# Low parts of the gelu rows in pairs of chunks, with four gelu buffers, in an expert feed-forward

### What does this kernel compute?

```python
def balanced_assignment(scores):
    T, E = scores.shape
    C = T // E
    taken = jnp.zeros((T,), dtype=bool)
    parts = []
    for e in range(E):
        s = jnp.where(taken, -jnp.inf, scores[:, e])
        _, idx = jax.lax.top_k(s, C)
        parts.append(idx)
        taken = taken.at[idx].set(True)
    return jnp.concatenate(parts)
...
routed = feat[sort_by_expert].reshape(E, C, D)          # E=8, C=1024, D=256
h = layer_norm(routed, ln_g, ln_b)
h = jax.nn.gelu(jnp.einsum('ecd,edf->ecf', h, w1) + b1[:, None, :])   # F=1024
h = jnp.einsum('ecf,efd->ecd', h, w2) + b2[:, None, :]
out = routed + h
```

### Which lines change?

VectorE leaves out `low_h` of the even chunks and makes the low parts of a pair of chunks in one instruction at the place of the odd one. `hf` has four buffers; `hlo_ready` counts pairs, and the three waits on it count so too. No order is changed.

```diff
-        hf = sb("hf", [P, 2, MT])
+        hf = sb("hf", [P, 4, MT])
@@ ScalarE
-                wait_after(ac, S.hlo_ready, g - 1)
-                ac.activation(hf[:, f % 2, :], banks[f % 2][:, :], ACT.Gelu_apprx_tanh, bias=b1s[:, e % 2, f:f + 1]
+                wait_after(ac, S.hlo_ready, g // 2 - 1)
+                ac.activation(hf[:, f % 4, :], banks[f % 2][:, :], ACT.Gelu_apprx_tanh, bias=b1s[:, e % 2, f:f + 1]
                               ).then_inc(S.gelu_done, 1)
...
-                ac.activation(hhi[:, f, :], hf[:, f % 2, :], ACT.Copy).then_inc(S.hhi_ready, 1)
+                ac.activation(hhi[:, f, :], hf[:, f % 4, :], ACT.Copy).then_inc(S.hhi_ready, 1)
@@ VectorE
             def low_h(e, kb, f):
+                if f % 2 == 0:
+                    return
                 ve.wait_ge(S.hhi_ready, FC * (2 * e + kb) + f + 1)
-                ve.tensor_tensor(hlo[:, f, :], hf[:, f % 2, :], hhi[:, f, :], ALU.subtract).then_inc(S.hlo_ready, 1)
+                a, b = slice(f - 1, f + 1), slice((f - 1) % 4, (f - 1) % 4 + 2)
+                ve.tensor_tensor(hlo[:, a, :], hf[:, b, :], hhi[:, a, :], ALU.subtract).then_inc(S.hlo_ready, 1)
@@ TensorE, down
-                pe.wait_ge(S.hlo_ready, FC * k + f + 1)
+                pe.wait_ge(S.hlo_ready, (FC * k + f) // 2 + 1)
```

### What does the profiler show before the change?

The page is one execution under the profiler, slowest core; times in us unless marked ns, Lnnn a source line. Parts: engine busy times, 40 slices in busy tenths (PEclk is TensorE's granted clock), DMA queues, the critical chain, the costliest instruction groups (busy, mean ns, idle before and its releaser), DMA issues.

```text
span 870.2 us, 15042 instructions
## 1 busy us (share of the span) xinstructions
PE 776.0 (89%) x4837; PEld 663.3 (76%) x4837; DVE 721.0 (83%) x1634; ACT 602.8 (69%) x1240; POOL 345.7 (40%) x460
## 2 busy tenths in 40 slices
PE   6999999999999999521499999999999999899996
PEld 5878888888888887410288888878888888798996
DVE  5589999999999999968889898998989989548441
ACT  2589898899889998410475856757667576685772
POOL 5234666665555547420404304334043240432421
PEclk9999999999999999865599999999999999999999
DMA  7311222222222211010403304123041140411210
GB/s 192 118 41 33 57 58 60 63 59 64 65 60 57 58 41 51 24 49 1 152 1 97 100 1 159 43 79 116 9 159 44 24 159 20 159 43 31 63 37 25
DMA packets 33807, 58.11 MB, mean 67 GB/s; under 512 B 5614, under 2 KB 25538, under 8 KB 33730
## 3 DMA queue, kind: packets, MB, share of 16 engines
q0 software_dynamic: 9216, 28.06, 12.0%
q1 hardware_dynamic: 23554, 28.47, 10.0%
q10 hardware_dynamic: 960, 0.63, 0.2%
HBM read 40.23 MB, written 16.91 MB: 66 GB/s over the span
## 4 chain that ended last, share of the span: by engine, by line
PE 27%; DVE 16%; issue 6%; DMA 5%; POOL 2%; ACT 2%; POOLq 0%; DVEq 0%; ACTq 0%
PE bank L1583 13%; PE bank L1600 12%; DMA hrow<-h_rows,lists 5%; DVE onehot L1200 4%; DVE hlo L1248 2%; POOL hrow L492 1%; DVE above L1104 1%; PE bank L1416 1%; DVE xhat L1256 1%; DVE cnt L1108 1%; DVE nlo L1244 1%; DVE lohot L1185 1%; DVE tokhot L1190 1%; ACT nbT L716 1%; PE bank L1598 1%
## 5 line engine op out<-in xcount | busy, mean ns | idle before, releaser
L492 POOL DMA_INDIRECT hrow<-h_rows,lists x64 | 71.2, 1112 | 241.9 <-DVE lists L1211 222.3
L1600 PE MATMUL bank<-w2hi,hhi 128*128 128x256 f32 x512 | 148.5, 290 | 0.0
L1600 PE MATMUL bank<-w2lo,hhi 128*128 128x256 f32 x512 | 144.6, 282 | 0.0
L1600 PE MATMUL bank<-w2hi,hlo 128*128 128x256 f32 x512 | 144.5, 282 | 0.0
L735 ACT ACTIVATE hf<-bank,b1s 128x512 f32<-128x512 f32 x128 | 87.3, 682 | 79.6 <-DVE hlo L1248 38.4
L1248 DVE TENSOR_TENSOR hlo<-hf,hhi 128x512 fp32r<-128x512 f32 x128 | 87.6, 688 | 53.6 <-ACT hhi L742 52.8
L499 POOL DMA_INDIRECT out_rows<-xhat,lists x64 | 66.7, 1042 | 108.5 <-DVE xhat L1256 93.0
L1410 PE MATMUL bank<-proj,eT 128*128 128x265 f32 (+1 forms) x384 | 99.3, 395 | 1.5 <-DVE r L972 1.5
L1600 PEld LDWEIGHTS bank<-w2hi,hhi 128*128 128x128 f32 x512 | 97.6, 191 | 1.7
L1600 PEld LDWEIGHTS bank<-w2lo,hhi 128*128 128x128 f32 x512 | 97.8, 191 | 1.2
L1600 PEld LDWEIGHTS bank<-w2hi,hlo 128*128 128x128 f32 x512 | 97.5, 190 | 0.0
(11 more groups left out here) (209 smaller groups left out, 1914.3 us busy)
## 6 DMA issues: line engine op xcount, KB each, us to landing
h_rows<-hrow SPq DMA_DIRECT2D x16, 520.0 KB, 3.4
w1s<-in_w SPq DMA_DIRECT2D x8, 1024.0 KB, 5.0
w2s<-in_w SPq DMA_DIRECT2D x8, 1024.0 KB, 8.9
erow<-in_table,row_of POOLq DMA_INDIRECT x64, 3.7
b2s<-in_b SPq DMA_DIRECT2D x8, 128.0 KB, 3.3
hrow<-h_rows,lists POOLq DMA_INDIRECT x64, 3.1
out_rows<-xhat,lists POOLq DMA_INDIRECT x64, 2.7
work<-in_proj ACTq DMA_DIRECT2D x1, 340.0 KB, 3.9
```

Of the source, the lines that this page charges most:

```text
L492: pl.indirect_dma_start(grow[:, kb, s, :], None, h1_rows, which).then_inc(g_rows[kb][s], 16)
L1600: x = mm(banks[2 + s][:, 0:D], h[:, f, a], w[:, f, :], start=False, stop=(f == FC - 1 and n == 2))
```

### How long did it take before?

| what | before |
|---|---|
| time, median of 3 runs | 870.32 us (869.97 to 872.02) |
| time of the profiled execution | 871.94 us |
| span of the profiled execution | 870.2 us |
| PE (TensorE matmul) busy | 776.0 us, 89% |
| DVE (VectorE) busy | 721.0 us, 83% |
| ACT (ScalarE) busy | 602.8 us, 69% |
| `hlo` on DVE, L1248 | 128 of 688 ns, 87.6 us; idle before them 53.6 us, of which 52.8 ended by ACT `hhi` |
| `hf` on ACT, L735 | 128 of 682 ns, 87.3 us; idle before them 79.6 us, of which 38.4 ended by DVE `hlo` |
| chain that ended last | PE 27%, DVE 16%, issue 6%, DMA 5% of the span |

### What was expected?

The prediction took TensorE, nearly always busy in the expert stage and meeting VectorE at the search steps, as the bound. 870.3 + 12.6 + 2.4 = 885.3 us, less a little slack, gave 884.5 us, range 878 to 889.

### What happened to the run time?

New time over old: 1.0207, so slower.

The changed kernel takes 888.77 us (median of 3 runs, 887.93 to 890.27) against 870.32 us: a ratio of 1.0207, with a 95% interval of 1.0187 to 1.0228. It is slower by some 18 us. The profiled execution took 887.93 us, with a span of 886.2 us against 870.2; it is the fastest of its three, and the profiled one of the kernel before was near its slowest, so the two spans differ by less, 16.0 us.

What follows compares the result with a forecast made beforehand.

Steps and rivals of the forecast that it cites:

- A saving on VectorE and on gelu's buffers: Expert stage: VectorE saves a little work and ScalarE's gelu waits less for a buffer; neither shortens TensorE's path.
- The price of a pair, 1.22 us: VectorE's low parts: one 1024-column subtraction takes 1.22 us against twice 0.69 us for two singles.
- `down` 0 starts 2.1 us later: First half of experts 0 to 5: TensorE waits for the pair behind `take_digit` 6; 6 x 2.1 = 12.6 us.
- `down` 4 starts 0.4 us later: Six experts: the pair of chunks 4 and 5 ends at 616.94, `down` 4 began at 616.64; 2.4 us in all.
- A little slack is found on the way: Allowance taken off the sum, with no place named: from 885.3 us to the predicted 884.5 us.
- The way to the other side: `down` 0's stall made up before the next gather, about 868 us; chances: faster by over 0.3% 0.04, within 0.3% 0.04.

### Why was the prediction right in direction and range, and what it left out?

The prediction was 884.5 us with a range of 878 to 889; measured were 888.77 us. The main cause of the outcome is the one that it named: the first `down` of an expert now waits for the low part of chunk 1, which VectorE makes only behind a step of the search that itself waits for TensorE. Moving that one pair of chunks back ahead of the step, with everything else of the change kept, brought the kernel from 888.8 to 871.1 us, a ratio of 0.9999 (0.9984 to 1.0013) to the kernel before. Putting that one later release alone into the kernel before, a release 1.5 us later in six experts, made it 9.9 us slower.

Point by point:

- *A saving on VectorE and on gelu's buffers, which doesn't shorten TensorE's path.* The saving is right, the second half only nearly. VectorE's busy time fell from 721.0 to 715.2 us, and gelu's waits for a buffer went from 38.4 to 0.3 us, though ScalarE then waited for TensorE instead. With the one pair moved back the time was that of the kernel before, although a smaller stall, 2.1 us in all, was still there: the pairing did give TensorE something back, about as much as that. The price of a pair, 1.22 us, taken from a subtraction of 1024 columns elsewhere, was met: 1224 ns on average. The Trainium skill, page "VectorE: DVE Perf Modes", section on the TRN2 errata, gives (N+151)/0.96 ns for an fp32 `tensor_tensor` of N columns. By that formula an estimate is 691 ns for 512 columns and 1224 ns for 1024, so a pair saves 158 ns against two singles; the trace agrees with both durations, 688 ns (mean) and 1224 ns. VectorE's total fell by less than 64 such savings, as the records of neighbours overlap: in the kernel with the pair moved back, the instruction behind a pair of 1.24 us starts 1.16 us after it.
- *`down` 0 starts 2.1 us later, in six experts, 12.6 us.* Right; its own times give 2.04 us (605.65 less 603.61). It started 2.10 to 2.16 us behind the count in place of 0.03 to 0.04, in all six experts that compute while a search runs, together 12.5 us. In the last two, which search nothing, it was 0.15 us each.
- *`down` 4 starts 0.4 us later, 2.4 us in all, as its pair is ready later.* Right: 0.35 us each, 2.1 us.
- *A little slack is found on the way.* Right in kind, too small in size: the forecast took off 0.8 us (885.3 to 884.5). TensorE's other waits in the expert stage fell from 16.8 us (6.4 + 6.0 + 3.0 + 1.4) to 10.5 us (5.1 + 2.7 + 1.8 + 0.9), which gave back 6.3 us. Most of it is the wait for gathered rows and their transposes, 9.0 to 4.5 us. A part is understood: VectorE writes the list of rows behind one subtraction fewer, so its gather is issued 0.6 us earlier against the rest. Beside that, in four of the experts GpSimd gets the four gathers behind a list out faster: their starts lie within 5.3 us (526.46 to 531.75) in place of 6.2 us (521.44 to 527.69). Why is not known, but it goes with the pairs and not with the delay: it is there in all three kernels with pairs, and in the kernel before with the one later release it is 6.2 us as before, and TensorE's other waits rose to 19.4 us.
- *What the sum left out: the clock.* It priced the stalls at their own length. In the changed kernel the granted clock fell to 0.5 (1.2 GHz) behind five of six of them, and matmuls of `down` started 0.22 us apart in place of 0.12. Over the execution (1 - 0.944) x 886.2 = 49.6 us of clock were withheld against (1 - 0.953) x 870.2 = 40.9 us before, 8.7 us more. That this belongs to the idle time and not to the delay is shown: with the idle time filled by useless matmuls and the delay kept, the clock stayed at 1.00 behind all six, and the kernel took 881.9 us, 6.9 us less. (In the whole stage it fell four times in place of ten; the kernel before has five falls, all behind the building of the lists.) Those 6.9 us are a net worth: with the stalls filled TensorE's other waits came to 12.0 us and not 10.5, so the slower TensorE had found about 1.5 us more of its inputs ready. The Trainium skill, page "TensorE: Matmul & The Clock Gate", section on the HAM clock gate, has a clock of 1.2 or 2.4 GHz that is set by how busy the engine has been; the trace agrees on both levels, and with the fall behind idle time.

The parts add up: 12.5 + 0.3 (the last two experts) + 2.1 + 8.7 - 6.3 = 17.3 us. The profiled span grew by 16.0 us, or by 16.9 us from the start of the expert stage on, since the profiled execution after came to it 0.9 us earlier. The medians differ by 18.5 us, and about 1 us of that is not accounted for. The two terms that were missing or too small, 8.7 and 6.3 us, have opposite signs, so the forecast came nearer than its sum deserved: that part of it was luck, and the measured time lies only just inside the range.

The way to the other side, that the stall is made up before the next gather because ScalarE and VectorE run ahead, did not happen beyond those 6.3 us. The search ties the engines together: a count that TensorE sends later is a flag that VectorE reads later. VectorE's waits for the counts rose from 3.6 to 32.6 us in the expert stage, so what it saved it spent waiting.

Not settled: why one of the six stalls, at 612 us, had no lower clock behind it, though TensorE was idle as long (1.95 us), and why the gathers go out faster with the pairs.

### What carries over to other kernels?

When two small instructions are merged into one, the first one's reader waits for the second one's place in the order. Look at what stands between the two places: if it is a step that waits for the very engine that reads the result, its whole round trip lands on that engine. The merged instruction belongs at the earlier place if its inputs are there by then, as here, where moving one line took away the whole loss. And a new stall of TensorE may cost more than its length: here stalls of 1.9 us brought a lower clock behind them, and stalls of 1.4 us did not.

### What did the runs show of the hardware?

- Idle stretches of TensorE of 1.92 to 1.98 us, in the middle of a stage in which it was busy 96% of the time (411.3 of 429 us before), were followed by the lower clock in five cases of six. Stalls of 1.39 to 1.42 us at the same place, in the kernel before with the one later wait, were followed by it in none of six. The length of one stall doesn't decide alone: behind the building of the lists the clock fell five times in the kernel before, after matmuls of 128x16 with no wait over 0.57 us.
- One stretch at the lower clock cost about 1.5 us: TensorE's start times fell from 1.14 us behind those of the kernel before (`down` 0, 438.31 against 437.17) to 2.67 us behind (the second transposes, 452.45 against 449.78), with no wait between.
- With 8 matmuls of 128x512 in the place of the idle time (2.07 us), the clock held at 1.00 all six times, and the kernel was 6.9 us faster, although TensorE had more to do.
